# A four-layer graph network of 64 graphs: the last layer's attention worked on inside the steps of the layer before it

### What does this kernel compute?

```
h = relu(layernorm(x)); x = x + L0(h)   # 8-head attention, masked by adj
h = relu(layernorm(x)); x = x + L1(h)   # deg * (h Wi + b) + adj (h Wj)
h = relu(layernorm(x)); x = x + L2(h)   # 4 GAT heads of 256, elu, one GAT head of 256, elu, FFN, layernorm
h = relu(layernorm(x)); x = x + L3(h)

def L3(X, A, W, a):                     # W: 256 x 128
    h = X @ W
    e = leaky_relu(h @ a[0] + (h @ a[1]).T, 0.2) + NEG * (1 - A)
    alpha = softmax(e, axis=-1)
    return concatenate([alpha @ h, h], axis=-1)
```

### What was edited?

The separate fourth stage is gone. Step t of the third stage now also holds the first normalisation of the last layer for group t-4 and its attention for group t-5, as functions called at fixed places between the parts of the third stage. The third stage so has one more step, t = 36. All of the last layer's products and transposes share PSUM bank 0 with the third stage's own transposes and features. The last layer has small buffers of its own, single ones; `h` and its transpose lie in the memory of the FFN weights in fp32, which are no longer read by then. The copy of the transposed `h` goes from VectorE to ScalarE, and the third stage's closing layer norm of group t-4 moves from the end of VectorE's step to its middle.

```diff
--- before.py
+++ after.py
...
-def last_stage_step(at, place, step):
-
-
-    i = at.t - at.groups - 1 if isinstance(at.t, int) else -1
-    if i >= 0:
-        t = i * PLACES + place - 2
-        step(Step(t, t % 4, at.groups))
...
+        h3 = sb("h3", [N, G, F3 + 2])
+        t4 = sb("t4", [N, G, N])
+        p4T = sb("p4T", [N, G, N])
+        st_last = sb("st_last", [N, G, 6])
+        mv_last = sb("mv_last", [N, G, 2])
+        var_last = sb("var_last", [N, G])
+        rstd_last = sb("rstd_last", [N, G])
+        mean_last = sb("mean_last", [N, G])
+        shift_last = sb("shift_last", [N, G])
...
-        stage4 = whs[:, :, :, :].rearrange("p a c d -> p (a c d)")
-        h3 = stage4[:, 0:4 * G * (F3 + 2)].rearrange("p (q c d) -> p q c d", q=4, c=G)
-        t4 = stage4[:, 2560:2560 + 2 * G * N].rearrange("p (a c n) -> p a c n", a=2, c=G)
-        p4T = stage4[:, 3072:3072 + G * N].rearrange("p (c n) -> p c n", c=G)
-        hT = stage4[:, 2048:2048 + KC * G * N].rearrange("p (k c n) -> p k c n", k=KC, c=G)
+        h_last = ffn1
+        hT = ffn2[:, :, :].rearrange("p k (c n) -> p k c n", c=G)
...
+        def last_pre_pool(pool, at):
+            there, g, _ = at.group(4)
+            if not there:
+                return
+            s = pre[3]
+            pool.wait_ge(s.stats, g * 2 + 2)
+            if positive(g):
+                pool.wait_ge(s.h, g)
+            nc.gpsimd.tensor_tensor(var_last[:, :], mv_last[:, :, 1], eps_tile[:, :], ALU.add).then_inc(s.norm, 1)
+            pool.wait_ge(s.norm, g * 4 + 1)
+            nc.gpsimd.tensor_tensor(rstd_last[:, :], var_last[:, :], pow_half[:, :], ALU.pow).then_inc(s.norm, 1)
+            pool.wait_ge(s.norm, g * 4 + 2)
+            nc.gpsimd.tensor_tensor(mean_last[:, :], mv_last[:, :, 0], rstd_last[:, :], ALU.mult).then_inc(s.norm, 1)
+            pool.wait_ge(s.norm, g * 4 + 3)
+            nc.gpsimd.tensor_tensor(shift_last[:, :], mean_last[:, :], minus_one[:, :], ALU.mult).then_inc(s.norm, 1)
...
+                def last_stats():
+                    dve.wait_ge(pre[2].x, ge + 1)
+                    for c in range(G):
+                        last = nc.vector.bn_stats(st_last[:, c, :], x_all[:, ge * G + c, :])
+                    last.then_inc(pre[3].stats, 1)
+
+                def last_moments():
+                    dve.wait_ge(pre[3].stats, ge * 2 + 1)
+                    if positive(ge):
+                        dve.wait_ge(pre[3].norm, ge * 4)
+                    for c in range(G):
+                        last = nc.vector.bn_aggr(mv_last[:, c, :], st_last[:, c, :])
+                    last.then_inc(pre[3].stats, 1)
+
+                def last_features():
+                    dve.wait_ge(h3_ready, gs + 1)
+                    xs = x_all[:, gs * G:(gs + 1) * G, F3:D]
+                    nc.vector.tensor_tensor(xs, xs, h3[:, :, 0:F3], ALU.add)
+
+                def last_top():
+                    dve.wait_ge(scores4, gs + 1)
+                    nc.vector.tensor_tensor(t4[:, :, :], t4[:, :, :], neg3[:, :].unsqueeze(1).broadcast_to([N, G, N]), ALU.add).then_inc(soft4, 1)
+                    dve.wait_ge(soft4, gs * 2 + 1)
+                    nc.vector.tensor_reduce(negtop4[:, :], t4[:, :, :], AX.X, ALU.max, negate=True).then_inc(soft4, 1)
+
+                def last_sum():
+                    dve.wait_ge(at4_full, gs + 1)
+                    nc.vector.reciprocal(rsum4_c[:, :], sum4[:, :]).then_inc(rsum4, 1)
+                    dve.wait_ge(rsum4, gs + 1)
+                    for c in range(G):
+                        xs = x_all[:, gs * G + c, 0:F3]
+                        last = nc.vector.scalar_tensor_tensor(xs, bank[0][:, c * F3:(c + 1) * F3], rsum4_c[:, c:c + 1], xs, ALU.mult, ALU.add)
+                    last.then_inc(pre[3].x, 1)
...
                     low_head(1, gm)
-                last_stage_step(at, 4, step3)
+                if s:
+                    last_features()
+                if e:
+                    dve.wait_ge(y_step, ge * 3 + 3)
+                    for c in range(G):
+                        last = nc.vector.scalar_tensor_tensor(y[:, c, :], y[:, c, :], mv_y[:, c, 0:1], gamma_row[:, 0, :],
+                                                              ALU.subtract, ALU.mult)
+                    last.then_inc(yn_ready, 1)
+                    dve.wait_ge(yn_ready, ge + 1)
+                    dve.wait_ge(y_norm, ge * 2 + 2)
+                    dve.wait_ge(pre[2].bias, ge + 1)
+                    for c in range(G):
+                        xs = x_all[:, bass.ds(ge * G + c, 1), :].rearrange("p a d -> p (a d)")
+                        last = nc.vector.scalar_tensor_tensor(xs, y[:, c, :], rstd_y[:, c:c + 1], xs, ALU.mult, ALU.add)
+                    last.then_inc(pre[2].x, 1)
+                if s:
+                    last_top()
...
                                             ALU.subtract).then_inc(outT_ready, 1)
-                last_stage_step(at, 5, step3)
+                if e:
+                    last_stats()
                 if f:
                     normalise(0)
+                if e:
+                    last_moments()
...
                     low_head(2, gm)
+                if s:
+                    last_sum()
                 if l:
                     dve.wait_ge(u_relu, gl + 1)
                     nc.vector.tensor_copy(uT_hi[:, :, :, :], uT[:, :, :, :]).then_inc(u_ready, 1)
                     dve.wait_ge(u_ready, gl * 2 + 1)
                     nc.vector.tensor_tensor(uT_lo[:, :, :, :], uT[:, :, :, :], uT_hi[:, :, :, :].bitcast(FP32),
                                             ALU.subtract).then_inc(u_ready, 1)
-                if e:
-                    dve.wait_ge(y_step, ge * 3 + 3)
-                    for c in range(G):
-                        last = nc.vector.scalar_tensor_tensor(y[:, c, :], y[:, c, :], mv_y[:, c, 0:1], gamma_row[:, 0, :],
-                                                              ALU.subtract, ALU.mult)
-                    last.then_inc(yn_ready, 1)
-                    dve.wait_ge(yn_ready, ge + 1)
-                    dve.wait_ge(y_norm, ge * 2 + 2)
-                    dve.wait_ge(pre[2].bias, ge + 1)
-                    for c in range(G):
-                        xs = x_all[:, bass.ds(ge * G + c, 1), :].rearrange("p a d -> p (a d)")
-                        last = nc.vector.scalar_tensor_tensor(xs, y[:, c, :], rstd_y[:, c:c + 1], xs, ALU.mult, ALU.add)
-                    last.then_inc(pre[2].x, 1)
                 if o2:
                     wh2_out()
...
+                def last_hT():
+                    act.wait_ge(hT3_full, gs + 1)
+                    if positive(gs):
+                        act.wait_ge(w3_full, gs)
+                    nc.scalar.copy(hT[:, :, :, :], bank[0][:, :].rearrange("p (k c n) -> p k c n", k=KC, c=G)).then_inc(hT3, 1)
+
+                def last_features():
+                    act.wait_ge(w3_full, gs + 1)
+                    if positive(gs):
+                        act.wait_ge(pre[3].x, gs)
+                    nc.scalar.copy(h3[:, :, :], bank[0][:, 0:G * (F3 + 2)].rearrange("p (c d) -> p c d", c=G)).then_inc(h3_ready, 1)
+
+                def last_scores():
+                    act.wait_ge(s4_full, gs + 1)
+                    if positive(gs):
+                        act.wait_ge(pT4_full, gs)
+                    for c in range(G):
+                        last = nc.scalar.activation(t4[:, c, :], bank[0][:, c * N:(c + 1) * N], ACT.Prelu,
+                                                    bias=h3[:, c, F3:F3 + 1], alpha=LEAK3)
+                    last.then_inc(scores4, 1)
+
+                def last_exp():
+                    act.wait_ge(soft4, gs * 2 + 2)
+                    for c in range(G):
+                        last = nc.scalar.activation(t4[:, c, :], t4[:, c, :], ACT.Exp, bias=negtop4[:, c:c + 1],
+                                                    accum_out=sum4[:, c:c + 1])
+                    last.then_inc(exp4, 1)
+
+                def last_probs_T():
+                    act.wait_ge(pT4_full, gs + 1)
+                    if positive(gs):
+                        act.wait_ge(at4_full, gs)
+                    nc.scalar.copy(p4T[:, :, :], bank[0][:, 0:G * N].rearrange("p (c n) -> p c n", c=G)).then_inc(pT4_ready, 1)
+
+                def last_pre():
+                    act.wait_ge(pre[3].norm, ge * 4 + 4)
+                    if positive(ge):
+                        act.wait_ge(hT3_full, ge)
+                    for c in range(G):
+                        last = nc.scalar.activation(h_last[:, c, :], x_all[:, ge * G + c, :], ACT.Relu,
+                                                    bias=shift_last[:, c:c + 1], scale=rstd_last[:, c:c + 1])
+                    last.then_inc(pre[3].h, 1)
...
                     exp_head(0)
+                if s:
+                    last_hT()
...
                     high_head(0, gm)
+                if s:
+                    last_features()
...
```

(195 more changed lines are left out.)

### What does the profiler show before the change?

The page is one execution under the profiler, slowest core; times in us unless marked ns, Lnnn a source line. Parts: engine busy times, 40 slices in busy tenths (PEclk is TensorE's granted clock), DMA queues, the critical chain, the costliest instruction groups (busy, mean ns, idle before and its releaser), DMA issues.

```text
span 1496.5 us, 32607 instructions
## 1 busy us (share of the span) xinstructions
PE 1386.1 (93%) x11733; PEld 1249.9 (84%) x11733; DVE 1149.1 (77%) x2764; ACT 1007.9 (67%) x3213; POOL 338.3 (23%) x684
## 2 busy tenths in 40 slices
PE   7999999999989997999999999999999999977676
PEld 6888888888879996889898888989888898976554
DVE  5788888766677776678878888787888878767676
ACT  5788888888755556666676676666667676645576
POOL 2222222222236661112112121211212111022232
PEclk9999999999999998999999999999999999989899
DMA  7500000000000000000000000000000000001112
GB/s 253 156 2 2 2 2 2 2 2 2 2 2 1 2 1 1 2 1 1 1 1 2 1 1 1 1 1 2 2 1 1 1 2 1 1 1 43 43 64 78
DMA packets 24000, 25.68 MB, mean 17 GB/s; under 512 B 1953, under 2 KB 23201, under 8 KB 23713
## 3 DMA queue, kind: packets, MB, share of 16 engines
q1 hardware_dynamic: 23120, 23.54, 4.8%
q10 hardware_dynamic: 720, 0.07, 0.0%
HBM read 15.21 MB, written 8.39 MB: 16 GB/s over the span
## 4 chain that ended last, share of the span: by engine, by line
PE 63%; ACT 19%; DVE 12%; issue 5%; POOL 0%; DMA 0%; SPq 0%; ACTq 0%; DVEq 0%; POOLq 0%
PE bank L1484 12%; ACT probs L1002 12%; PE bank L1512 10%; PE bank L1497 7%; PE bank L1585 3%; PE bank L1282 3%; PE bank L1399 2%; PE bank L1390 2%; PE bank L1445 2%; PE bank L1447 2%; PE bank L1446 2%; PE bank L1469 2%; PE bank L1576 2%; PE bank L1433 2%; DVE probsT L918 2%
## 5 line engine op out<-in xcount | busy, mean ns | idle before, releaser
L1002 ACT ACTIVATE probs<-bank,negtop 128x128 f32<-128x128 f32 x512 | 185.3, 413 | 48.5 <-DVE negtop L718 48.5
L319 POOL TENSOR_TENSOR var_eps<-mv,eps_tile 128x2 f32<-128x2 f32 x128 | 43.9, 343 | 544.5 <-DVE mv L305 544.5
L1512 PE MATMUL bank<-wout_hi,headsT_hi 128*128 128x258 f32 x512 | 151.6, 296 | 0.0
L335 ACT ACTIVATE h<-x_all,shift,rstd 128x256 f32<-128x256 f32 x256 | 140.1, 598 | 10.2 <-POOL shift L325 10.2
L1512 PE MATMUL bank<-wout_lo,headsT_hi 128*128 128x258 f32 x512 | 145.4, 284 | 0.0
L1512 PE MATMUL bank<-wout_hi,headsT_lo 128*128 128x258 f32 x512 | 144.8, 283 | 0.0
L1497 PE MATMUL bank<-probsT,whs 128*128 128x128 f32 x1024 | 137.9, 279 | 0.0
L529 POOL TENSOR_TENSOR var_y<-mv_y,eps_tile 128x2 f32<-128x2 f32 x32 | 6.6, 206 | 553.0 <-DVE mv_y L876 553.0
L1002 ACT ACTIVATION_READ_ACCUMULATOR probs<-bank,negtop 128x1 f32 x512 | 129.7, 253 | 0.0
L1497 PEld LDWEIGHTS bank<-probsT,whs 128*128 128x128 f32 x1024 | 126.2, 194 | 0.5
L783 DVE TENSOR_TENSOR headsT_lo<-em,headsT_hi 128x512 fp32r<-128x512 f32 x128 | 112.1, 876 | 3.7 <-ACT headsT_hi L1109 2.6
(11 more groups left out here) (241 smaller groups left out, 4479.0 us busy)
## 6 DMA issues: line engine op xcount, KB each, us to landing
x_all<-in_x SPq DMA_DIRECT2D x32, 256.0 KB, 2.8
out_x<-x_all SPq DMA_DIRECT2D x32, 256.0 KB, 2.1
wh<-in_L_gnn_W_heads SPq DMA_DIRECT2D x2, 512.0 KB, 9.0
a_heads<-in_L_gnn_a_heads SPq DMA_DIRECT2D x1, 1024.0 KB, 11.2
wout<-in_L_gnn_W_out SPq DMA_DIRECT2D x1, 1024.0 KB, 11.3
raw<-in_L_gnn_W SPq DMA_DIRECT2D x1, 512.0 KB, 4.6
ffn<-in_L_gnn_w SPq DMA_DIRECT2D x2, 256.0 KB, 7.6
probsT<-in_L_gnn_Wq SPq DMA_DIRECT2D x1, 256.0 KB, 3.6
```

Source lines behind the costliest of these rows:

```text
L335: last = nc.scalar.activation(h[:, p, c, :], x_all[:, bass.ds(g * G + c, 1), :].rearrange("p a d -> p (a d)"), ACT.Relu, bias=shift[:, p, ...
L1002: last = nc.scalar.activation(probs[:, r, i, :], bank[4 + r][:, i * N:(i + 1) * N], ACT.Exp, bias=negtop0[:, r, i:i + 1], scale=float(DH) ...
L1512: last = nc.tensor.matmul(bank[5 + c][:, 0:D + 2], src[:, i, o, c, :], w[:, k, :], start=(k == 0 and src is headsT_hi and w is wout_hi), s ...
```

### How long did it take before?

| what | value |
|---|---|
| time, median of 3 runs | 1498.92 us (1494.44 to 1499.18) |
| profiled execution | 1498.35 us, span 1496.5 us |
| PE busy | 1386.1 us, 93% of the span |
| PE weight loads busy | 1249.9 us, 84% |
| DVE busy | 1149.1 us, 77% |
| ACT busy | 1007.9 us, 67% |
| POOL busy | 338.3 us, 23% |
| chain that ended last | PE 63%, ACT 19%, DVE 12%, issue 5% |

### Faster or slower?

The edit saved 3.4% of the run time.

The kernel after takes 1447.2 us (median of 1447.07, 1447.19 and 1447.21; a fourth execution, at a mean granted clock of 0.556 for 0.985 in the others, took 2235.78 us and is left out) for 1498.71 us before in the same comparison: ratio 0.9662, 95% interval 0.964 to 0.9684, so 51.5 us or 3.4% less.

What follows compares the result with a forecast made beforehand. The prediction took TensorE to bound full steps and a three-engine chain the tail. 1499 us less 115 of tail plus 100 (3.7 us in each of 27 steps) gave 1484, leaned to 1481; range 1456 to 1508 us.

Steps and rivals of the forecast that it cites:

- TensorE bounds a full step of the third stage, and a chain through three engines the tail: Third stage: TensorE sets the 23.68 us full step; in the 191 us after the last one, a three-engine chain leaves TensorE partly idle.
- The tail shrinks by 115 us: After the last full step: 191 us become 76, five draining steps of 16, 17, 16, 13, 11 us plus 3 for the last store.
- The new normalisation on ScalarE adds 0.8 us of wait per step: End of each of 27 full steps: ScalarE's 1.1 us normalisation before the cast hT_hi makes TensorE wait 0.8 us more.
- The last layer's work on TensorE costs 2.9 us per step: Each of 27 full steps: features and attention 1.7 us, eight transposes 1.4 us, taken as 2.9 us at the third stage's clock.
- The strongest way to a slower kernel: Last layer's chain through bank 0: TensorE waits at two or three more places, 1.5 us per step, 1521 us; slower 0.17.
- The three terms: Tail saving of 115 us; in each of 27 full steps, 2.9 us of TensorE work and 0.8 us of new wait.

### Why was the prediction too high?

**The main cause of the measured 51.5 us.** From the end of the last full step the kernel before needed 194.7 us: 130.7 us in which steps of the fourth stage stood inside the third stage's last ones, and 64.0 us of the fourth stage alone, a ring through three engines at 4.06 us per group. Merged, the tail is 84.8 us, and the last layer costs 2.19 us per full step: saved 109.9, paid 58.7 over 27 steps. That the fourth stage was a ring is shown by a run that only put ScalarE's normalisation ahead of the copy it stood behind: 4.06 became 3.56 us and the kernel 16.5 us faster. That the full step is TensorE's time is shown by doing the last layer's features twice: 0.87 us more per step, 29.5 us in all.

**The condition, which the prediction did not see.** The change also moves 1.75 us of layer norm on VectorE from the end of a step to its middle. Alone, in the kernel before, this move gave 16.0 us. With it taken back in the merged kernel, together with 1.0 us of the last layer's statistics, which have to follow it, a step took 27.46 us for 25.87 and the kernel 1504.86 us, 0.4% slower than before the change. (In this run ScalarE's new normalisation also stood one step later, which alone changed nothing.) The two parts are not a sum: merged without the move wins nothing, the move alone 16 us, both 51.5.

**Step by step.**

- *TensorE bounds a full step of the third stage, and a chain through three engines the tail.* Right, by the runs with the features doubled and with the ring cut.
- *The tail shrinks by 115 us, to 76 from the next step's second FFN product.* It shrank by 109.9 us, and 80.9 us are left from that product, 5 more than forecast. The parts were off both ways: the first draining step took 23.5 us for 16, the next two 15.7 and 16.5 for 17 and 16, and the last two with the last store 25.1 for 27.
- *The new normalisation on ScalarE adds 0.8 us of wait per step.* This is the step that failed. The forecast read "TensorE waits for hT_lo on VectorE", saw the cast hT_hi on ScalarE ahead of it, and took the cast for the cause. The trace before had the answer: the cast was ready 1.86 us before VectorE started hT_lo, and until 0.59 us before that start VectorE was busy with its own layer norm, which the diff moves away, and then with two short adds. Measured, the wait went away instead: from the start of the last record ahead of the features to theirs, 0.75 us became 0.12, so 0.63 us less per step. The layer norm moved alone, in the kernel before, gives the same 0.12. Moving ScalarE's normalisation to the next step, where ScalarE waits anyway, changed nothing (1448.46 for 1447.2 us). From +0.8 to -0.63 us over 27 steps is about 39 us of the miss.
- *The last layer's work on TensorE costs 2.9 us per step.* Close as a sum, by luck. The step grew by 2.19 us with 0.63 given back, so 2.82 us were added. Of these 0.32 us are a wait that the forecast's sum did not have, and 2.50 the products, about 0.4 less than priced. The price was too high because the forecast divided the busy time of a lone stage by its records and got 0.142 us for a fp32 record and 0.177 for a transpose. In that stage each short group ended before the next began, so its last record was counted in full, and part of the stage ran at a lower granted clock, 0.90 between 1350 and 1400 us. Eight feature records take 1.18 us in the chain of waits where the stage runs alone, 0.89 us in a full step, where the next group starts inside the last of them. Doubled features cost 0.109 us per record, and four transposes start 0.36 to 0.44 us ahead of what follows them, 0.09 to 0.11 each. The Trainium skill, on the page "Perfetto Trace Analysis", section "Identifying the Most-Contended Engine", calls matmul busy time a bad measure of nearness to the limit, since matmuls are pipelined; that 0.142 busy costs 0.109 agrees. The Trainium skill, on the page "TensorE: Matmul & The Clock Gate", section "Back-to-back issue gap", gives about 81 ns for a matmul of 128 columns with its weight load. The fp32 records here took 109, and the measurement decides.
- *The strongest way to a slower kernel: the single bank 0 makes TensorE wait at two or three more places, 1.5 us per step.* It came at one place and small: 0.32 us per step ahead of the attention product, for a copy that ScalarE makes only behind its third-stage work. The slower kernel was near all the same, by another way, VectorE's order.

The three terms, 39 us for the wait and 2 us for the added time (0.08 us over 27 steps) less the 5 us of the tail, are 36 of the 37 us between the forecast's sum, 1484, and the measured 1447.2.

### What carries over to other kernels?

When a wait names an engine, look at what that engine did before it started, and not only at its input: in-order engines delay a result by what stands ahead of it. Check it by the distance between starts, as a modelled end can hide a part of a wait. Then look in the diff for every instruction that moves, as a small move can carry the whole gain. A loop that runs as a ring over several engines is cheap to hide under a loop that one engine bounds; price it by the distance from start to start in the busy loop, not by busy time in the loose one.

### What did the hardware show beside?

In the last 13.3 us of the kernel after, where one group's chain runs alone and TensorE is busy for 5.72 us, the granted clock is 0.50 of full speed, the 1.2 GHz level. Four records of the last product take 1.23 us there, for 0.71 us in a full step. In nine turns of the fourth stage alone, in the kernel before, TensorE was busy for 27.57 of 36.51 us (76%), and the granted clock was 1.00, the full 2.4 GHz. The windows of the kernel after, and that product in its chain:

```profile
1414.00:1432.00 18.00, 10.05 (x54) 8.16 (x54) 9.51 (x29) 6.12 (x16) 3.44 (x10) 0.79 0.05 16
1432.00:1445.30 13.30, 5.72 (x20) 3.93 (x20) 2.05 (x6) 2.84 (x9) 0.00 (x0) 0.50 0.12 39
```

```profile
1440.65 1.23 PE bank L1636 x4
```
